# Cross attention with values of three or four key tiles in a group, and another order at each batch's start

### Which function is being tuned?

```python
q = (dst @ Wq.T).reshape(B, T_q, H, D_K)          # dst = layernorm(x): 16 x 64 x 256
k = (src @ Wk.T).reshape(B, T_k, H, D_K)          # src = ctx_1024: 16 x 1601 x 256
v = (src @ Wv.T).reshape(B, T_k, H, D_K)
scores = jnp.einsum('bqhd,bkhd->bhqk', q, k) + bias[None]
scores = jnp.where(mask, scores, -1000000000.0)
attn = jax.nn.softmax(scores, axis=-1)
out = jnp.einsum('bhqk,bkhd->bqhd', attn, v).reshape(B, T_q, H * D_K)
return out @ Wo.T
...
x = x + _L0_xattn_ref(ctx_1024, _layernorm(x, axis=-1), mask, Wq, Wk, Wv, Wo, rel_bias)
x = x + _L0_attn_ref(_layernorm(x, axis=-1), W_attn, W_proj)
x = x + _L0_ffn_ref(_layernorm(x, axis=-1), ...)  # eight heads with gated experts
```

### Which lines change?

The values of a batch's tiles are done in four groups (after tiles 3, 6 and 9, and the last four in the next batch's first slot) where they were done in seven. The ring of exponentials grows from 4 tiles to 5, and the ring of low key halves shrinks from 3 to 2. In the first chunk of a batch both K products come together, and the S products of the batch in front come right behind them, not at the end of their own batch's list; the last batch keeps its S at its end.

```diff
--- before.py
+++ after.py
@@ -98,7 +98,7 @@
     ctx, V, x1, ident = s["ctx"], s["V"], s["x1"], s["ident"]
     HG = 4
     PAIRS = H // 2
-    PTR, QR, K2R, LEAD = 4, 3, 3, 2
+    PTR, QR, K2R, LEAD = 5, 3, 2, 2
     cH = sb("cH", [P, 2, KT, 512], F32R)
     cL = sb("cL", [P, 2, KT, 512], F32R)
     kHL = [sb(f"kHL{i}", [P, HG, TK + 1], F32R) for i in range(2)]
@@ -129,7 +129,7 @@
     v1 = V[1].rearrange("p t h e -> p (t h e)")
     xnT = v1[:, 0:KT * TOK].rearrange("p (k t) -> p k t", k=KT)
     wq = v1[:, KT * TOK:KT * TOK + KT * 4 * P].rearrange("p (k g f) -> p k g f", k=KT, g=4)
-    qD = pT
+    qD = pT[:, 0:HG, :]
     onehotb = near.rearrange("p a k -> p (a k)")[0:PARTS * BUCKETS, 0:NEAR + TQ - 1]
     m16 = m8[0:B, :]
     stats = s["stats2"]
@@ -162,16 +162,22 @@
 
     def uses_of(j):
 
+
         for c in range(NC):
             yield (j, c, "K", 0), 1.3
+            if c == 0:
+                yield (j, c, "K", 1), 1.3
+                yield from (((j - 1, 0, "S", i), 0.6) for i in range(2))
             yield (j, c, "V", 0), 1.0
             yield from (((j, c, "A", p), 0.8) for p in range(2))
-            yield (j, c, "K", 1), 1.3
+            if c:
+                yield (j, c, "K", 1), 1.3
             yield from (((j, c, "A", p), 0.8) for p in range(2, 4))
             if len(CHUNKS[c]) > 2:
                 yield (j, c, "V", 1), 1.0
             yield from (((j, c, "A", p), 0.8) for p in range(4, PAIRS))
-        yield from (((j, 0, "S", i), 0.6) for i in range(2))
+        if j == B - 1:
+            yield from (((j, 0, "S", i), 0.6) for i in range(2))
 
     def projections(c):
         return [(0, c, "K", 0), (0, c, "V", 0), (0, c, "K", 1)] + [(0, c, "V", 1)] * (len(CHUNKS[c]) > 2)
@@ -189,8 +195,7 @@
     QUERY = [[("query", 2 * g + half) for g in range(HG)] for half in range(2)]
     NEARK, NEARQ = [("dT", i) for i in range(4)], [("dN", i) for i in range(4)]
     lead = (MASK + projections(0) + NEARK + projections(1)[:1] + TURN[0] + projections(1)[1:] + NEARQ + QUERY[0]
-            + projections(2) + TURN[1] + mixed(QUERY[1], maxima(0)) + mixed(projections(3), maxima(1)) + maxima(2) + maxima(3)
-            + [(0, 0, "S", i) for i in range(2)])
+            + projections(2) + TURN[1] + mixed(QUERY[1], maxima(0)) + mixed(projections(3), maxima(1)) + maxima(2) + maxima(3))
     ahead = [use for use in lead if len(use) == 2]
 
     FIRST, LAST = -LEAD, NKT * B + 5
@@ -240,7 +245,8 @@
     def values_in(g):
 
         t = g % NKT
-        return [n for n in ((g - 1,) if t == 0 else (g - 2, g - 1) if t % 2 == 0 else ()) if is_slot(n)]
+        tiles = range(g - 4, g) if t == 0 else range(g - 3, g) if t in (3, 6, 9) else ()
+        return [n for n in tiles if is_slot(n)]
 
     def k2_unit(g):
 
```

### What did one profiled run look like?

One profiled execution on the slowest core, in us unless ns is written; L12 is line 12 of the kernel. 1 busy time (PEld: TensorE's weight loads), 2 busy tenths in 40 slices (PEclk: granted clock), 3 DMA queues, 4 the chain that ended last, 5 costly groups with the idle time before them and its releaser, 6 DMA issues. The chain is left out here.

```text
span 1418.8 us, 35940 instructions
## 1 busy us (share of the span) xinstructions
PE 1318.5 (93%) x14426; PEld 1134.4 (80%) x14426; DVE 966.5 (68%) x2482; ACT 848.6 (60%) x1562; POOL 633.2 (45%) x502
## 2 busy tenths in 40 slices
PE   6889999999999999999999967758979999999997
PEld 5578988898898889888988846646868888888885
DVE  7466676667757776777677425325978888888887
ACT  4357767767777777677777736655634444444442
POOL 2624343443334333433342014332147776777764
PEclk9989999999999999999999968768989999999998
DMA  4423323233323333232222241000011011110000
GB/s 128 121 50 81 79 75 80 74 78 79 83 72 79 77 78 77 61 99 77 63 74 63 56 171 62 2 1 1 1 60 61 1 60 60 60 38 23 1 1 30
DMA packets 70293, 86.47 MB, mean 61 GB/s; under 512 B 18304, under 2 KB 56944, under 8 KB 68848
## 3 DMA queue, kind: packets, MB, share of 16 engines
q1 hardware_dynamic: 70128, 84.18, 21.4%
HBM read 54.78 MB, written 3.15 MB: 41 GB/s over the span
## 5 line engine op out<-in xcount | busy, mean ns | idle before, releaser
L458 ACT ACTIVATE pT<-ps,mcols 128x512 f32<-128x512 f32 (+1 forms) x416 | 309.1, 775 | 94.1 <-PE ps L391 56.6
L514 POOL TENSOR_TENSOR cL<-ctx,cH 128x512 fp32r<-128x512 f32 (+1 forms) x64 | 122.9, 1921 | 441.1 <-ACT cH L417 359.3
L470 DVE TENSOR_TENSOR kHL<-ps,kHL 64x512 fp32r<-64x512 f32 (+2 forms) x256 | 146.7, 573 | 191.0 <-ACT kHL L430 186.5
L477 DVE CUSTOM_DVE_ANT_0 ps<-ps,mneg 128x512 f32<-128x512 f32 (+1 forms) x384 | 231.9, 650 | 33.7 <-PE ps L354 31.3
L390 PE MATMUL ps<-qh,kHL 128*128 128x256 f32 (+1 forms) x832 | 218.9, 286 | 0.1
L391 PE MATMUL ps<-q,k 128*128 128x256 f32 (+1 forms) x832 | 214.5, 281 | 0.0
L354 PE MATMUL ps<-kHL,qh 128*128 128x512 f32 (+2 forms) x512 | 174.7, 374 | 8.8 <-issue 5.2
L1498 ACT ACTIVATE f_part<-late_ps,f_gate 128x256 f32<-128x256 f32 x256 | 107.4, 471 | 112.1 <-PE late_ps L1608 112.1
L1457 POOL TENSOR_TENSOR f_acc<-f_acc,f_part 128x512 f32<-128x512 f32 x128 | 165.4, 1292 | 14.5 <-ACT f_part L1498 14.5
L1515 DVE SCALAR_TENSOR_TENSOR f_vh<-late_ps,f_gate,f_vh 128x128 f32<-128x128 f32 x448 | 157.2, 351 | 21.0 <-PE late_ps L1580 0.8
L390 PEld LDWEIGHTS ps<-qh,kHL 128*128 128x128 f32 (+1 forms) x832 | 153.7, 185 | 8.1 <-ACT pT L458 1.6
(11 more groups left out here) (201 smaller groups left out, 2923.9 us busy)
## 6 DMA issues: line engine op xcount, KB each, us to landing
k<-kHL SPq DMA_DIRECT2D x192, 128.0 KB, 2.4
ctx<-in_ctxT SPq DMA_DIRECT2D x32, 512.0 KB, 4.5
vraw<-in_vw SPq DMA_DIRECT2D x8, 1024.0 KB, 5.1
oraw<-in_ow SPq DMA_DIRECT2D x8, 1024.0 KB, 7.1
ctx<-in_ctxT SPq DMA_DIRECT2D x16, 321.0 KB, 4.0
ctx<-in_ctxT SPq DMA_DIRECT2D x16, 256.0 KB, 4.2
m<-in_mask SPq DMA_DIRECT2D x16, 200.1 KB, 4.1
q_store<-pT SPq DMA_DIRECT2D x2, 1024.0 KB, 4.9
```

The costliest lines, as they stand in the source:

```text
L458: act.activation(pT[0:kw, g % PTR, c], psS[0:kw, u % 3, :], ACT.Exp, bias=s["mcols"][0:kw, 1, t, b:b + 1], scale=s["mcols"][0:kw, 0, t, b: ...
L470: v.tensor_tensor(kHL[par][other, 2 * i + g, k0:k0 + w], bank(n)[rows, 0:w], kHL[par][rows, 2 * i + g, k0:k0 + w].bitcast(F32), ALU.subtra ...
L477: v.tensor_tensor_reduce(bank(n)[:, 0:w], bank(n)[:, 0:w], bias, 1.0, -3e38, ALU.add, ALU.max, mx[:, par, i, c:c + 1]).then_inc(maxed, 1)
```

### How fast was the old version?

| what | value |
|---|---|
| time, median of 3 (range) | 1417.17 us (1416.85 to 1420.74) |
| profiled execution: its time, its span | 1420.67 us, 1418.8 us |
| TensorE matmul busy | 1318.5 us (93%) |
| TensorE weight load busy | 1134.4 us (80%) |
| VectorE, ScalarE, GpSimd busy | 966.5, 848.6, 633.2 us |
| value matmuls (L405), 6656 records | 114.7 us busy |
| copy of low key halves (L564) by DMA, issue to landing, median | 2.4 us |

### What happened to the run time?

The kernel now needs 2.9% more time.

The changed kernel took 1459.55 us (median of 4 runs, 1458.38 to 1460.94) against 1417.91 us for the kernel before: a ratio of 1.0289, 95% interval 1.0274 to 1.0304. It is slower by 41.6 us, where 14 us less were forecast.

What follows compares the result with a forecast made beforehand. The prediction took TensorE as the limit, busy 98.96 of 100 us. Grouping 12 us plus the key-product wait 7 us, less 5 us given back, made 14 us saved: 1403 us, range 1394 to 1412.

Steps and rivals of the forecast that it cites:

- TensorE is the limit, so time taken from its stream counts in full: Between about 100 and 800 us TensorE is busy 98.96 of 100 us; savings there count fully unless something starves it.
- the term of 2 to 4 us for new short waits: Longer value groups and the later shift were to make some new short waits, costing 2 to 4 us.
- A group's entry and exit cost 0.25 us, 48 fewer save 12 us: Value products: three fewer groups in each of 16 batches, at about 0.25 us each, save 12 us.
- The first chunk's second K waits for the bank of the first, 0.67 us a batch, and the change ends that: Key products in a batch's first chunk: ending this wait gives about 9 us in 15 batches, perhaps 7 net.
- The shift still has a tile's time before the scores that need it: The shift, now behind both key products at the front, was still to have a tile's time before its scores.
- At the end four tiles of values stand behind the last scores instead of one, about 2 us: End of the last batch: more tiles of values behind the last scores give back about 2 us.
- The lead-in gains 1 or 2 us: At the kernel's lead-in, the change was to gain 1 or 2 us.
- The 5 us given back in all: Sum set against the savings: last batch's end, new short waits and the lead-in's gain, 5 us together.
- The other side: the ring of two for the low key halves: Copies for each batch's first tile 2 us late in 15 batches, shift late too: about 1427 us; slower 0.06.

### Why was the prediction wrong?

**The main cause.** The changed kernel is 41.6 us slower because TensorE now waits twice in nearly every batch, 1.65 us at the second chunk's first product A (queries by keys, whose row maxima VectorE takes) and 1.58 us at that chunk's second V product (values). Putting both K products (keys) of the first chunk and the S of the batch in front at the head of the list pushed the second chunk's first K product from slot 0 into slot 1 (a slot is the program's share for one key tile), right ahead of its V product and its A. Moving only this K product back into slot 0 removed both waits and took the time from 1459.6 to 1423.5 us. The first wait is for the split of that K on ScalarE and VectorE. In slot 1 ScalarE had an exponential to do first, so the split took 2.97 us, against 2.07 in slot 0, and only 1.4 us of TensorE's work lay ahead of the A, against 2.6. By these numbers some 0.9 us of the wait is the place and the rest the short distance, an estimate; no run tells the two apart. Leaving the K in slot 1 and putting its first two A further behind helped by only 8 us (1451.9), but it brought the chunk's second K into slot 1 as well. The second wait comes through VectorE's multiply behind the reciprocal, held from 0.75 to 2.53 us by a subtraction of GpSimd: with that subtraction a slot earlier the multiply took 0.57 us, the V wait was left in one batch only, and the kernel took 1436.3 us. What remains against the kernel before is the grouping: with the K put back the kernel took 1423.5 us with the long groups and 1410.2 with the old ones.

**Step by step.**

- *TensorE is the limit, so time taken from its stream counts in full.* This step failed, and it carried the sum: its condition, that nothing else begins to starve TensorE, did not hold. It failed together with the term of 2 to 4 us for new short waits: between 100 and 780 us TensorE's waits rose from 6.3 to 55.4 us. TensorE was busy 99% because its program had work at hand while the split and the shift were awaited, and part of that work was the value groups. Taking small groups away, in the old order, left the A behind the first chunk's second K waiting 1.39 us instead of 0.17, and the S waiting 0.96 us for the maxima: grouping alone took 1464.0 us. With the new order alone and the old groups, GpSimd held the multiply nearly as long (2.20 us), but a group of two stood ahead of that V product, and its wait was 0.4 us at most and not 1.58. At the A and at this V product the difference is 1.2 us, about what a group of two costs (1.11). That the groups filled these waits is read from such places; no run put a group back at one place alone. Grouping cost 45 us in the old order, 4 us on top of the change's order, and 13 us in that order with the K put back. In none of the three was it worth anything. The two S and K moves do mend what the grouping opens: the 0.96 us wait for the maxima, 14 times with grouping alone, occurs once in the changed kernel. But they open others.
- *A group's entry and exit cost 0.25 us, 48 fewer save 12 us.* The mechanism is right and the size nearly: groups of two, three and four tiles cost 1.11, 1.57 and 2.00 us, so 0.21 us a group and 9.9 us in all. The waits took it back.
- *The first chunk's second K waits for the bank of the first, 0.67 us a batch, and the change ends that.* A misreading. The K in the trace that waited has 512 columns, and the first chunk has 256: it was the second chunk's second K, and what it waited for was ScalarE's copy of a V product. And 0.67 us was the weight load's idle time; the matmul's own was 0.27, so 15 batches had 4 us to give and not the 7 that were put down (and 15 times 0.67 is 10, not 9). The wait is gone in the changed kernel, where larger ones stand; with the K put back it returned under the long groups, at 0.42 us a batch, and not under the old ones.
- *The shift still has a tile's time before the scores that need it.* This held: in the changed kernel the only waits of scores are for key copies, and the S products waited for the maxima once, 1.0 us.
- *At the end four tiles of values stand behind the last scores instead of one, about 2 us.* Not one but three stood there before, and the cost lies elsewhere. With the K put back, from the last S to the last denominator product are 31.6 us with the grouping and 27.6 without (797.1 to 828.7 and 788.8 to 816.4). Of these 4.0 us, 3.3 are three waits for key copies into the ring of two; from the last scores on it is 0.2 us (the values take 1.98 us and not 1.80).
- *The lead-in gains 1 or 2 us.* With the K put back, the first denominator product came at 136.1 us and not at 139.7. The 5 us given back in all is the far end of the prediction's own terms (2 + 4 - 1).
- *The other side: the ring of two for the low key halves.* The kernel did get slower, but not through this: waits for these copies come to 6.0 us in the whole cross attention, five waits of 2.2 us at most. (And 15 copies 2 us late would make 1433 us of 1403, not 1427.) The rival that counted, a use pushed into a later slot, right ahead of what needs its result, was not on the list. It could have been found without the chip: laying the list of uses out by slot, before and after, shows that K in slot 1 with its A in the same slot.

Left open: with the K put back and without the grouping, the new order took 1410.2 us, 8 us less than the kernel before. About 4 us of that come before the first denominator product (135.5 us against 139.7), and about 6 us in the 13 batches behind it (617.5 us against 623.6; the two profiled executions differ by 11.3 us). TensorE's listed waits are no shorter there (8.2 us against 6.3, 100 to 780 us), so what in a batch became shorter was not located. The two rings were changed only together with the groups, so their part in grouping's cost was not measured alone; what is seen of the shorter one are copy waits of 6.0 us in the changed kernel, 5.1 with the K put back, 2.2 with the grouping alone and none in the kernel before.

### What carries over to other kernels?

Work on the limiting engine that seems wasteful because it is cut in small pieces may be what it does while others finish: before merging pieces, look at which dependent instruction stands behind each piece and how long its producer takes. When a list of uses is reordered, look at the slot in which every later use now falls, at what its readers have to do in that slot, and at how much work lies before its result is needed; a single use moved over a slot's border was worth 36 us here. A high busy share says that time can be lost in full, not that time taken away is gained.

### What did the runs show of the hardware?

VectorE's multiply L495 reads two SBUF tensors, and whenever GpSimd's subtraction L555 had started before it and was still running, it ended 0.27 to 0.28 us after that subtraction, at whatever point it began: 2.53 us when it began 0.14 us after GpSimd, 1.40 us when it began 1.26 us after (the new order with the old groups), 0.42 us when nothing overlapped. The one V wait that was left with the subtraction a slot earlier is of the same kind: there the multiply took 2.41 us and ended 0.28 us after another GpSimd subtraction that had begun before it (L520). The multiply's 0.75 us in the kernel before was already such a wait, cut short; there it began 1.94 us after the subtraction (2.39 us long) and ended 0.28 us after it. The Trainium skill, in "SBUF — State Buffer", section "Who interferes with whom", says that a VectorE instruction with two SBUF inputs contends with a GpSimd instruction that reads SBUF, and that the one that starts first holds the shared ports for its whole length while the other is blocked entirely. The trace agrees: the multiply's end follows GpSimd's end by 0.27 to 0.28 us in both kernels. VectorE's recorded time for an instruction can thus be mostly another engine's.
